# The adaLN block: modulation vectors three and four computed on VectorE, GpSimd and ScalarE, the fifth and sixth moved behind unit 15

### What does this kernel compute?

```python
x = L0_attn_hidden_states                                  # (2, 512, 512), B = 2
mod = (_silu(L0_c) @ L0_wmod).reshape(2, 6, 1, 512)        # c (2, 512), wmod (512, 3072)
sa, ca, ga, sb, cb, gb = (mod[:, i] for i in range(6))
ga = (2 * (ga >= 0) - 1) * jnp.maximum(jnp.abs(ga), 0.25)  # gb likewise
h = _layernorm(x) * (1 + ca) + sa
x = x + ga * attention(h)      # per head: sig(q) @ M / (sig(q) @ z + eps), then @ Wo.T summed over groups
h = _layernorm(x) * (1 + cb) + sb
x = x + gb * ffn(h)            # base linear layer + router softmax over 15 + low-rank experts
return x
```

### Which lines change?

Vectors 2 and 3 (`ga`, `sb`) no longer go through TensorE. Their weights are laid out transposed, so that each output sits on a partition and its 512 terms lie along it; silu(c) is spread over all partitions by eight small matmuls and two copies at the start (`silu_row`). VectorE forms vector 2 with eight multiply-and-sum passes (`gate_part`) in units 5 to 11. GpSimd forms the products of vector 3 (`shift_product`) and ScalarE sums them (`shift_add`) in units 8 to 11. `mod_rows` and `mod_transpose` of vector 4 go behind unit 15, those of vector 5 into output tile 0, and their dependants follow. One of four warm-up matmuls goes. SyncE's queue is put in another order, and the router's one-hot table is built after the units.

```diff
@@ -48,7 +48,8 @@
-MOD_STEPS = {3: 2, 8: 3, 10: 4, 13: 5}
+GATE_PARTS = {5: (0, 1), 7: (2, 3), 8: (4,), 10: (5, 6), 11: (7,)}
+SHIFT_PARTS = {8: (0, 1), 9: (2, 3), 10: (4, 5), 11: (6, 7)}
...
@@ -92,6 +93,7 @@
         inv_gate = gate_rep[:, 2 * B, :]
+        srow = gate_rep[:, 2 * B - 1:2 * B + 1, :]
...
@@ -156,6 +158,16 @@
...
+        def turned(name, k):
+            return ring[:, slot(name), k * HID:(k + 1) * HID]
+        def shift_part(k, b):
+            if b == 1:
+                return turned("mod3", k)
+            return mrow[:, :] if k == KC - 1 else gate_rep[:, k, :]
...
@@ -248,8 +262,12 @@
                     sp.wait_ge(piece_done, 2 * i + 2)
+                elif name == "mod2":
+                    sp.wait_ge(raw_ready, KC * B)
+                elif name == "mod3":
+                    sp.wait_ge(shift_sum, KC * B)
                 elif name.startswith("mod"):
-                    sp.wait_ge(mod_done, i - 1)
+                    sp.wait_ge(mod_done, i - 3)
...
@@ -304,12 +322,14 @@
             sp.dma_start(mapi[:, :], map_d.broadcast_to([P, NR])).then_inc(map_in, 16)
-            sp.dma_start(fbias[:, :], fb_d.broadcast_to([P, FW])).then_inc(bias_in, 16)
...
                 sp.dma_start(wosum[:, 4 * a:4 * a + 4, :], wo_d[0][:, a]).then_inc(wo_in[0][a], 16)
-            for name in ITEMS[5:10]:
-                if name == "fw0":
-                    sp.wait_ge(wo_in[2][1], 16)
+            load("mod3")
+            sp.wait_ge(wo_in[2][0], 16)
+            load("mod4")
+            sp.wait_ge(wo_in[2][1], 16)
+            sp.dma_start(fbias[:, :], fb_d.broadcast_to([P, FW])).then_inc(bias_in, 16)
+            for name in ("mod5", "fw0", "fw1"):
...
@@ -322,8 +342,7 @@
-            for g in range(2):
-                gate_rows(g)
+            gate_rows(0)
...
@@ -334,6 +353,7 @@
                 load(name)
+            gate_rows(1)
...
@@ -436,9 +456,27 @@
                     rstd(2, 0, TPB, TILES)
-            for g in range(1, G):
-                for a in range(2):
-                    wo_add(g, a)
+            def shift_product(n):
+                k, b = divmod(n, B)
+                if n == 0:
+                    landed(pool, "mod3")
+                    pool.wait_ge(srow_ready, B)
+                    pool.wait_ge(piece_ready, KC)
+                pool.tensor_tensor(shift_part(k, b), turned("mod3", k), srow[:, b, :], ALU.mult).then_inc(prod_ready, 1)
+            wo_add(1, 0)
+            wo_add(1, 1)
+            for n in range(4):
+                shift_product(n)
+            wo_add(2, 0)
+            for n in range(4, 6):
+                shift_product(n)
+            wo_add(2, 1)
+            for n in range(6, 8):
+                shift_product(n)
+            wo_add(3, 0)
+            wo_add(3, 1)
...
@@ -499,15 +537,26 @@
             def mod_evac(i):
-                act.wait_ge(mod_done, i - 1)
-                if i == 2:
+                act.wait_ge(mod_done, i - 3)
+                if i == 4:
                     act.wait_ge(pieceT_done, KC)
-                else:
-                    act.wait_ge(modT_done, i - 2)
-                if i == 4:
+                    act.wait_ge(shift_sum, KC * B)
...
                 else:
+                    act.wait_ge(modT_done, 1)
...
+            def silu_row(b):
+                act.wait_ge(srow_done, b + 1)
+                act.activation(srow[:, b, :], ps_main[b][:, :], ACT.Copy).then_inc(srow_ready, 1)
+            def shift_add(n):
+                k, b = divmod(n, B)
+                act.wait_ge(prod_ready, n + 1)
+                act.activation(shift_part(k, b), shift_part(k, b), ACT.Copy,
+                               accum_out=mods[:, 2, k, b:b + 1]).then_inc(shift_sum, 1)
...
@@ -536,7 +585,8 @@
                 act.wait_ge(t_done, n + 1)
-                act.wait_ge(mods_ready, 2)
+                act.wait_ge(mods_ready, 1)
+                act.wait_ge(shift_sum, KC * B)
...
@@ -618,6 +668,8 @@
+            for b in range(B):
+                silu_row(b)
...
@@ -628,25 +680,29 @@
                     den_rows(0)
-                if u in MOD_STEPS:
-                    mod_evac(MOD_STEPS[u])
+                for n in SHIFT_PARTS.get(u, ()):
+                    shift_add(n)
...
                     r_rows(0)
-                if u in (6, 15):
-                    gate_row(u // 15)
+                if u == 14:
+                    gate_row(0)
...
                     q_hi(2 * (u - 11))
+            mod_evac(4)
...
                 if s == 0:
+                    mod_evac(5)
                     den_rows(1)
+                if s == 1:
+                    gate_row(1)
...
@@ -741,16 +797,20 @@
...
-                dve.wait_ge(modT_done, i)
+                dve.wait_ge(modT_done, 1)
...
-                dve.wait_ge(modT_done, 3 * g + 1)
                 raw, sign, lim = gcol[:, 0, :, :], gcol[:, 1, :, :], gcol[:, 0, :, :]
-                step(dve.tensor_reduce(raw, ps_mod[:, :].rearrange("p (k q r) -> p r k q", k=KC, q=4)[:, 0:B, :, :], AX.X, ALU.add))
+                if g == 0:
+                    dve.wait_ge(raw_ready, KC * B)
+                else:
+                    dve.wait_ge(modT_done, 2)
+                    dve.wait_ge(growT_done, 1)
+                    step(dve.tensor_reduce(raw, ps_mod[:, :].rearrange("p (k q r) -> p r k q", k=KC, q=4)[:, 0:B, :, :], AX.X, ALU.add))
...
@@ -759,6 +819,17 @@
+            def gate_part(n):
+                k, b = divmod(n, B)
+                if n == 0:
+                    landed(dve, "mod2")
+                    dve.wait_ge(srow_ready, B)
+                if n >= 2:
+                    dve.wait_ge(raw_ready, n - 1)
+                dve.scalar_tensor_tensor(out=turned("mod2", k) if b else ps_mod[:, :], in0=turned("mod2", k), scalar=1.0, in1=srow[:, b, :],
+                                         op0=ALU.mult, op1=ALU.mult, accum_out=gcol[:, 0, b, k:k + 1]).then_inc(raw_ready, 1)
...
@@ -840,10 +911,10 @@
                     mw_lo(h)
-                if u in (5, 14):
-                    gate_cols(u // 14)
-                if u in (9, 12):
-                    mod_finish(u // 3 - 1)
+                for n in GATE_PARTS.get(u, ()):
+                    gate_part(n)
+                if u == 12:
+                    gate_cols(0)
...
@@ -868,14 +939,14 @@
                     ln1_lo(n)
-                if u == 8:
-                    dve.wait_ge(map_in, 16)
-                    step(dve.tensor_copy(mapf[:, :], mapi[:, :]))
-                    for e in range(E):
-                        step(dve.tensor_scalar(oneh[:, e, :], mapf[:, :], float(e), SCALING, ALU.is_equal, ALU.mult))
...
                 mw_lo(h)
+            mod_finish(3)
+            dve.wait_ge(map_in, 16)
+            step(dve.tensor_copy(mapf[:, :], mapi[:, :]))
+            for e in range(E):
+                step(dve.tensor_scalar(oneh[:, e, :], mapf[:, :], float(e), SCALING, ALU.is_equal, ALU.mult))
...
@@ -940,6 +1011,7 @@
                     recip_cols()
+                    gate_cols(1)
...
@@ -996,12 +1068,10 @@
                 landed(pe, f"mod{i}")
-                if i == 2:
-                    pe.wait_ge(piece_ready, KC - 1)
-                if i in (4, 5):
-                    pe.wait_ge(mods_ready, i - 3)
-                if i == 3:
+                if i == 4:
                     pe.wait_ge(grow_ready, 1)
+                else:
+                    pe.wait_ge(mods_ready, 1)
...
@@ -1019,6 +1089,14 @@
+            def silu_row(b):
+                pe.wait_ge(silu_ready, 2)
+                for k in range(KC):
+                    ins = pe.matmul(ps_main[b][:, k * P:(k + 1) * P], sct[:, k, b:b + 1].broadcast_to([P, P]), ident[:, :],
+                                    start=True, stop=True, skip_group_check=True)
+                ins.then_inc(srow_done, 1)
...
@@ -1046,6 +1124,8 @@
...
                 if half == 0 and ks[0] == 0:
+                    if u < 2:
+                        pe.wait_ge(srow_ready, u + 1)
...
@@ -1174,8 +1254,10 @@
             pe.wait_ge(const, 3)
-            for i in range(4):
+            for i in range(3):
                 pe.matmul(ps_main[0][:, :], ident[:, :], ident[:, 0:1].broadcast_to([P, S]), start=True, stop=True)
+            for b in range(B):
+                silu_row(b)
...
@@ -1200,12 +1282,10 @@
                     query(u, 1)
-                if u in (4, 13):
-                    mod_transpose(2 if u == 4 else 5)
-                if u in (5, 14):
-                    gate_transpose(u // 14)
-                if u + 1 in MOD_STEPS:
-                    mod_rows(MOD_STEPS[u + 1])
+                if u == 12:
+                    gate_transpose(0)
+                if u == 15:
+                    mod_rows(4)
...
@@ -1214,8 +1294,8 @@
                     fold(h)
-                if u in (8, 11):
-                    mod_transpose(u // 3 + 1)
+                if u == 15:
+                    mod_transpose(4)
...
@@ -1226,8 +1306,13 @@
                     den(1, 1)
```

(12 more changed lines are left out.)

### What did one profiled run look like?

One profiled execution on the slowest core, in us unless ns is written; L12 is line 12 of the kernel. 1 busy time (PEld: TensorE's weight loads), 2 busy tenths in 40 slices (PEclk: granted clock), 3 DMA queues, 4 the chain that ended last, 5 costly groups with the idle time before them and its releaser, 6 DMA issues.

```text
span 169.2 us, 2483 instructions
## 1 busy us (share of the span) xinstructions
PE 162.5 (96%) x858; PEld 125.6 (74%) x858; DVE 110.0 (65%) x258; ACT 77.7 (46%) x162; POOL 86.6 (51%) x115
## 2 busy tenths in 40 slices
PE   6799999999999999999999999999999999999992
PEld 2265568986566867565578898898988989889982
DVE  3946587815572477856424898776766677767763
ACT  3015484359915455465211881552542515437620
POOL 2866699700102259256992369999244292537000
PEclk9999999999999999999999999999999999999999
DMA  5999999899999999955200920000101010010105
GB/s 156 323 363 409 420 381 427 327 285 275 231 200 201 213 207 250 235 182 178 118 5 7 384 116 0 0 0 0 66 2 62 0 62 4 12 52 0 62 0 186
DMA packets 7811, 27.07 MB, mean 160 GB/s; under 512 B 1628, under 2 KB 1904, under 8 KB 5880
## 3 DMA queue, kind: packets, MB, share of 16 engines
q1 hardware_dynamic: 6648, 20.63, 33.5%
q0 software_dynamic: 864, 6.29, 18.5%
q10 hardware_dynamic: 288, 0.01, 0.1%
HBM read 24.78 MB, written 2.14 MB: 159 GB/s over the span
## 4 chain that ended last, share of the span: by engine, by line
PE 88%; DMA 5%; DVE 2%; SPq 1%; issue 1%; ACT 1%; DVEq 0%; ACTq 0%
PE bank L1133 26%; PE bank L1061 26%; PE bank L1149 5%; PE bank L1151 5%; PE bank L1150 5%; DMA ring<-wmod_dram 5%; PE bank L1112 4%; PE bank L1170 3%; PE bank L1007 2%; PE bank L1075 2%; PE bank L1042 2%; PE bank L1098 1%; PE bank L1014 1%; PE bank L984 1%; PE bank L1031 1%
## 5 line engine op out<-in xcount | busy, mean ns | idle before, releaser
L1061 PE MATMUL bank<-HT,WQ 128*128 128x512 f32 x192 | 49.3, 402 | 0.5 <-ACT HT L515 0.2
L1061 PEld LDWEIGHTS bank<-HT,WQ 128*128 128x128 f32 x192 | 34.7, 188 | 13.3 <-issue 3.6
L515 ACT ACTIVATE bank<-bank,mods 128x128 f32<-128x128 f32 (+1 forms) x39 | 17.0, 485 | 21.3 <-PE bank L1042 21.3
L1133 PE MATMUL bank<-MW_hi,ql 128*128 128x512 f32 x64 | 25.0, 391 | 0.0
L767 DVE SCALAR_TENSOR_TENSOR sig<-bank,bqs,et 128x512 f32<-128x512 f32 x16 | 12.0, 749 | 17.2 <-ACT et L559 17.2
L557 ACT ACTIVATE et<-bank,bqs 128x512 f32<-128x512 f32 x16 | 11.0, 684 | 23.4 <-PE bank L1061 23.3
L1149 PE MATMUL bank<-WQ,HT 128*128 128x328 f32 x64 | 21.2, 331 | 0.0
L1151 PE MATMUL bank<-WQ,HT 128*128 128x328 f32 x64 | 20.0, 313 | 0.0
L426 POOL DMA_DIRECT2D wosum<-wo_dram x6 | 5.4, 925 | 25.9 <-DMA wosum<-wo_dram 25.9
L1150 PE MATMUL bank<-HT 128*128 128x328 f32 x48 | 15.0, 312 | 0.0
L886 DVE TENSOR_TENSOR et<-bank,gate_rep 128x512 f32<-128x512 f32 x8 | 5.5, 690 | 13.6 <-PE bank L1133 13.6
(11 more groups left out here) (142 smaller groups left out, 330.9 us busy)
## 6 DMA issues: line engine op xcount, KB each, us to landing
wosum<-wo_dram POOLq DMA_DIRECT2D x6, 1024.0 KB, 11.3
ring<-wmod_dram SPq DMA_DIRECT2D x4, 1024.0 KB, 11.5
x_sb<-x_dram SPq DMA_DIRECT2D x8, 256.0 KB, 6.8
ring<-wmod_dram SPq DMA_DIRECT2D x4, 512.0 KB, 8.4
wosum<-wo_dram SPq DMA_DIRECT2D x2, 1024.0 KB, 11.4
ring<-rscr SPq DMA_DIRECT2D x2, 1024.0 KB, 5.6
out_dram<-x_sb SPq DMA_DIRECT2D x7, 256.0 KB, 2.0
ring<-fw_dram SPq DMA_DIRECT2D x2, 655.0 KB, 12.4
```

The source lines that it names most:

```text
L515: return act.activation(dst, src, ACT.Identity, bias=shift, scale=scale)
L1061: ins = pe.matmul(q_bank(u)[:, :], WQ[:, w, h, k, :], HT[:, b, half, k, :], start=(half == 0 and k == 0 and w == 0), stop=(half == 1 and k ...
L1133: ins = pe.matmul(o_bank(t)[:, :], lhs, MW[w][:, h, :], start=(h == 0 and a == 0 and w == 0), stop=(h == HEADS - 1 and a == 1))
```

### What were the times without the change?

| kernel before | value |
|---|---|
| median of 3 runs | 171.45 us (170.89 to 173.38) |
| profiled execution, its own time | 171.82 us |
| profiled execution, span of the records | 169.2 us |
| TensorE busy / its granted clock | 162.5 us, 96% of the span / 1.0 |
| VectorE, ScalarE, GpSimd busy | 110.0, 77.7, 86.6 us |

### Faster or slower?

Slower: a run takes 2.9% more time than it did.

| | before | after |
|---|---|---|
| median | 171.84 us (170.89 to 173.38, 4 runs) | 175.99 us (175.43 to 177.64, 4 runs) |
| ratio | | 1.0292, 95% interval 1.0249 to 1.0335: slower |
| profiled execution: time / span | 171.82 / 169.2 us | 176.44 / 173.8 us |
| busy PE, DVE, ACT, POOL | 162.5, 110.0, 77.7, 86.6 us | 162.5, 127.4, 83.0, 96.9 us |

The median before is of four runs here, of three above. The forecast was 169.5 us with a range of 167.8 to 171.9 us; the time lies 4.1 us above the range. Lines of the changed kernel have higher numbers (L1141 is the query projection that was L1061, L1213 the output projection that was L1133).

What follows compares the result with a forecast made beforehand. The prediction took TensorE, 96% busy, to bound the kernel where the change acts. From 2.8 us taken out, about 0.7 us of waiting and 0.3 us at ScalarE were deducted, leaving about 1.9 us: 169.5 us, range 167.8 to 171.9.

Steps and rivals of the forecast that it cites:

- 2.8 us of TensorE work taken out: Two `mod_rows` at 0.99 us and two `mod_transpose` at 0.41 us leave TensorE's queue, 2.8 us in all.
- 0.7 us of waiting: Ahead of unit 8, the 0.99 us taken out becomes about 0.7 us of waiting for ScalarE, little regained.
- 0.3 us at ScalarE: In units 8 to 11, `shift_add` adds 1.6 us each to ScalarE, delaying the denominators' row copy; perhaps 0.3 us lost.
- TensorE's queue bounds the kernel, so what leaves it counts: TensorE, 96% busy and nearly without gaps: work leaving its queue counts unless a new wait fills the place.
- The start is neutral: At the start, small matmuls fall where TensorE waits for first weights, replacing a warm-up matmul; no cost expected.
- Vectors 4 and 5 only move, at equal cost: The TensorE work of vectors 4 and 5 moves to later places and costs the same there; no gain or loss.
- VectorE has room for its passes: VectorE was said to have room for its added passes; no cost was put on them.
- The late load of fw1 just fits: Behind unit 15, after `mod_rows(4)` frees its slot, a load of some 4 us on idle queues just fits.
- The prediction's 177 us: Strongest opposite case: fw1 takes 12.4 us, GpSimd ends about 8 us late, layer norm 2 and TensorE wait; about 177 us.
- The prediction's own check of GpSimd's stretch of splits: GpSimd's weight splitting began at 77.89 us and ended 1.65 us before it was next needed at 90.28 us.

### Why was the prediction wrong?

The measured outcome is 2.9% slower (175.99 us against 171.84 us; ratio 1.0292, interval 1.0249 to 1.0335), where 169.5 us and about 1.9 us of gain were forecast.

**The main cause was a term that the sum did not have: the one-hot table.** The change also moves the building of the router's one-hot table, a cast and eight operations of 15 elements, from unit 8 on VectorE to behind the units. The prediction named neither it nor its place. In unit 8 the eight took 1.64 us; behind the units GpSimd splits the feed-forward weights, VectorE's operations went on only as GpSimd's ended (four of the eight lasted 1.5 us each), and the eight took 8.37 us. The gate multiplication of tile 0, which had come at 87.83 us after 5.36 us of idle time on VectorE, came at 90.14 us. Layer norm 2 of tile 0 and the reciprocals of the denominators hang on it. TensorE stood 0.66 us ahead of the first transposes of layer norm 2, and 1.69 and 0.68 us at the router's transpose and the low-rank matmuls of tile 0; between 93.08 and 112.70 us of the kernel before it fell from 1.7 us behind to 4.5 us behind. With the table alone put into unit 9, while GpSimd was idle, the changed kernel took 172.8 us, a ratio of 1.0063 (1.0017 to 1.0109). With the table alone moved in the kernel before, that one took 175.14 us, 1.0183 (1.0094 to 1.0272). The table's place is worth about 1.8 to 2.3% of the time, and the rest of the change, instead of a gain, costs about 0.6% (0.2 to 1.1%).

**The rest gained nothing either, for a second reason.** The sum began with 2.8 us of TensorE work taken out, and took off 0.7 us of waiting and 0.3 us at ScalarE; that comes to 1.8 us, where it said about 1.9. Taking things one by one:

- *TensorE's queue bounds the kernel, so what leaves it counts.* Half right. TensorE was busy 96% of the span, but in several places the next wait was less than a microsecond away. The 2.8 us were sized rightly (0.99 us for a vector's matmuls, 0.41 us for its transposes). With the matmuls and transposes of vectors 2 and 3 nearly all cut from the kernel before (about 2.3 of the 2.8 us), and nothing put in their place, it took 0.5% less, 0.8 us (ratio 0.9951, 0.991 to 0.9993; the span 1.0 us shorter). So even without the new work this part gives about 0.8 us, at most 1.5 us by the interval, and the forecast of 1.9 us lay above it.
- *The start is neutral.* Right: the first query matmul began at 12.25 us, at 12.26 us in the kernel before.
- *The matmuls ahead of unit 8 mostly fill a wait for ScalarE.* Right. In that kernel taking them out brought nothing there: TensorE stood 0.38 us for sig, and the twelve query matmuls took 3.41 us in place of 3.06 us.
- *Vectors 4 and 5 only move, at equal cost.* Not borne out. They are paid again in full behind unit 15, but in the units not all that was taken out arrived. At unit 15's query TensorE had been relieved of all four vectors, 4 x 1.40 = 5.6 us, and was 74.37 - 71.53 = 2.84 us ahead of the kernel before. The 2.8 us of vectors 4 and 5 came after that, and the lead was gone. How much of what is missing lies with their old places and how much with the passes below is open: no run left vectors 4 and 5 alone in place.
- *VectorE has room for its passes.* Wrong in units 8 and 11. In unit 8 a pass of 0.69 us took 3.36 us beside two products of GpSimd; TensorE then stood 0.17 us for the sig behind it. In unit 11 the last pass stood ahead of the query normalisation that TensorE waits for: from unit 11's query to unit 12's it took 57.57 - 53.51 = 4.06 us, against 3.64 us in the kernel before, which also had 0.36 us of transposes in between. With both the passes and the products cut to one column and the table in unit 9, the way from unit 11's query to unit 12's took 3.51 us, against 4.41 us with the whole passes. The three small steps that finish vector 2 cost another 0.6 us in unit 12: with the table in unit 9, moving them to unit 14 shortened the way from unit 12's query to unit 13's from 3.79 to 3.19 us. The first of them, on 8 elements per partition, took 1.24 us there beside a subtraction of GpSimd, in place of 0.17 us: the table's trouble on a small scale.
- *ScalarE's sums cost 0.3 us at the copy of the denominators' reciprocals.* Not seen: the copy ended at 52.90 us and TensorE used it at 53.03 us without idle time.
- *The late load of fw1 just fits.* Right as a load: it was issued by 76.30 us and landed by 80.38 us. GpSimd stood 4.02 us for it and ended its splits at 89.86 us, 1.2 us later than before, and layer norm 2 asked for it at 92.59 us. With the table in unit 9 fw1 was just as late and the time was 172.8 us. Beside the table, the later splits held more of it: 8.37 us, against 5.70 us with the table moved alone. The prediction's 177 us, for a load that comes 8 us too late, lie close to the measured number by chance; the mechanism was another.

The prediction's own check of GpSimd's stretch of splits asked only what waits for GpSimd, not what runs beside it.

How VectorE came to be held agrees with a page that bears on it. The Trainium skill, "SBUF — State Buffer", section "Who interferes with whom", says that VectorE and GpSimd share one pair of SBUF ports, held for a whole instruction, and that a VectorE operation contends for it in a two-port mode (as a scalar operation can be) or with two SBUF inputs beside a GpSimd operation that reads SBUF. By that rule the trace agrees: the scalar operations on the table and the pass with two SBUF inputs were held, while a subtraction with one input in PSUM took its usual 0.69 us and a reduction from PSUM 0.18 us beside GpSimd's split.

### What carries over to other kernels?

Before moving a small operation, ask what the other engine of the shared pair does at its new place: eight operations of about 0.2 us each (1.64 us together) took 8.37 us beside GpSimd's long ones, and the profile books that as busy time, not as a wait. On a queue that is 96% busy, work taken out gave only as much as the nearest wait behind it allowed (0.8 us for 2.3 us here); go from removal to removal and note when the next operand would have been ready. And work that "only moves" is paid at its new place and may have been free at its old one; the 0.99 us of matmuls ahead of unit 8 was nearly free in the kernel before.

### What did the runs show of the hardware that was not expected?

- A VectorE operation can be held over more than one instruction of GpSimd. This pass of 0.69 us waited through two products (timelines of the changed kernel, VectorE and GpSimd):

```profile
44.92 3.36 DVE L831 SCALAR_TENSOR_TENSOR bank<-ring,gate_rep 128x512 f32<-128x512 f32 x1
```

```profile
44.88 1.59 POOL L466 TENSOR_TENSOR mrow<-ring,gate_rep 128x512 f32<-128x512 f32 x1
46.12 1.60 POOL L466 TENSOR_TENSOR ring<-ring,gate_rep 128x512 f32<-128x512 f32 x1
```

- A small operation is held too: one of 15 elements per partition lasted 0.174 us with GpSimd idle and up to 1.525 us beside it.
- A stretch of GpSimd work whose own results are in time can thus set the time: GpSimd stood idle for 2.73 us between its last split and its next operation.
